# Tile 1's attention tail placed among gate products in a sandwich block on Trainium2

## The chip, the cores and the metric

The kernel runs on the 8 cores of one Trainium2 chip. Each core takes 256 of the 2048 rows of x (two tiles of 128, called tile 0 and tile 1 here) and computes them to the end; the cores exchange nothing. The metric is the device time of the slowest core in microseconds (us).

## The reference, cut to what matters

```python
qkv = einsum('bsc,cf->bsf', x, Wqkv) + bqkv       # x: (1, 2048, 1024) after a layer norm; d = 256
attn = softmax(einsum('bqd,bkd->bqk', q, k) / sqrt(d))
out = einsum('bqk,bkd->bqd', attn, v)
x = x + layernorm(out @ Wo + bo)                   # Wo: 256 x 1024
up, gate = layernorm(x) @ W_up.T, silu(layernorm(x) @ W_gate.T)   # 2752 x 1024
x = x + layernorm((gate * up) @ W_down.T)
```

## The kernel before

All arithmetic is float32. A product on TensorE (PE) is split: an operand is a *high* part (a rounding copy, made on ScalarE, ACT) plus a *low* part (the rest, a subtraction on VectorE, DVE), and `three` (L896) issues high x high, high x low and low x high. So each operand of a product passes ACT and then DVE, and a PE step waits for the low part of its input.

The order of every engine's queue is written out by hand; semaphores join the queues. SP issues all loads, POOL (GpSimd) computes the reciprocal roots of the norms (`rstd`, L365) and some low parts.

Attention weights the normed rows of x, not v: for each of the two tiles, `weigh_rows(q, t)` (L1007) adds the product of the transposed probabilities of row tile t with 128 rows of x, in two halves of 512 columns, to two banks of PSUM; 16 row tiles make tile q's weighted sum. What follows is called here the tail of tile q. ACT scales the sum by the softmax denominator (`scale_output`, L531); PE transposes it, eight blocks of 128 (`output_columns`, L1019); PE multiplies by wv, eight products of 512 columns and eight of 256 (`project_values`, L1028, matmuls L1034 and L1036); ACT and DVE add the parts (`value_out`); PE transposes the result, two blocks (`value_columns`, L1039); PE multiplies by Wo, twelve matmuls (`project_output`, L1043). `attention_norms` (L802) on DVE adds the bias, takes the first norm (statistics, POOL's root, one pass), adds x, and takes the second norm in the same way; PE transposes the normed rows (`normed_columns`, L1053), and ACT and DVE split them.

PE's order (L1062 to L1087) is 8 row tiles of tile 0, with the transposes of the last probability blocks of tile 0 and those of tile 1 among them, 8 of tile 1, 8 of tile 0, and 8 of tile 1 with tile 0's tail among these; then tile 1's tail by itself with tile 0's normed columns, and then the gate products.

The feed-forward part runs over groups (c, q): c counts chunks of 512 hidden columns. A group's weights are four *items* of 1 MB, and a group needs 4 x 4 sets of `three` (`gate_up`, L1089). Items pass eight slots: SP loads one when its slot is free (for the first eight, when the row tiles of x in that memory are done, `pv1_done`, L337), ACT casts it (`item_high`, L558), DVE subtracts (`item_low`, L828). `EARLY_ITEMS` (4) items come before wo's load in SP's queue. Group (0, 0) uses items 0 to 3 and tile 0, (1, 0) items 4 to 7, then (0, 1) and (1, 1) use the same items with tile 1. ACT's order is at L580 to L601, DVE's at L853 to L875.

At the end DVE forms y times its root plus x1 for each half, and ACT adds the shift (minus the mean times the root) and gives the half to SP for the store.

Of the kernel before, what the change touches and what calls it, by code (L numbers as in the profile page):

```python
# [24 lines left out]
P = 128  # L25
# [39 lines left out]
EARLY_ITEMS = 4  # L65
FIRST_ROWS = 8
# [18 lines left out]
def transformer_block(nc, x, xt, wq, wkt, wv, wo, bqkv, bo, wffn, out):  # L85
# [48 lines left out]
    o_t = [at("o_t0", 192, [2, KC, P], F32R), at("o_t1", 144, [2, KC, P], F32R)]  # L134
# [55 lines left out]
    y_shift = tiny("y_shift", [QT])  # L190
# [99 lines left out]

    with nc.Block() as block:

        @block.sync
        def _(sp):
# [33 lines left out]
            for n in range(ITEMS):  # L328
# [19 lines left out]
        def _(pool):  # L348
# [42 lines left out]
            pool.wait_ge(wv_highed, 1)  # L391
            pool.tensor_tensor(wv_sb[:, :, LOW, :], wv_raw[:, :, LOW, :], wv_sb[:, :, HIGH, :].bitcast(F32), ALU.subtract).then_inc(wv_lowed, 1)
# [8 lines left out]
        def _(act):  # L401
# [115 lines left out]
            row_high(11)  # L517
            probs_high(0, 1)
            row_high(12)
            probs_high(0, 2)  # L520
            row_high(13)
            exponentials(1)
            probs_high(0, 3)
            row_high(14)
            row_high(15)
            act.wait_ge(wv_loaded, 16)
            act.copy(wv_sb[:, :, HIGH, :], wv_raw[:, :, LOW, :]).then_inc(wv_highed, 1)
            for g in range(BLOCKS):
                probs_high(1, g)

            def scale_output(q):  # L531

                act.wait_ge(sum_inverted, q + 1)
                act.wait_ge(pv1_done, TILES) if q else act.wait_ge(pv0_done, 1)
                for h in range(HALF):
                    act.activation(o_sb[q][:, cols(h, BANK)], ps[:, 4 + 2 * q + h, :], ACT.Copy, scale=inv_sum[:, q:q + 1]).then_inc(o_copied, 1)

            def output_columns(q):
                for h in range(HALF):
                    act.wait_ge(ot_ready, HALF * q + h + 1)  # L540
                    act.copy(o_t[q][:, HIGH, 4 * h:4 * h + 4, :], spread(h, 4)).then_inc(ot_high, 1)
# [11 lines left out]
            def normed_columns(q):  # L553
                for h in range(HALF):
                    act.wait_ge(nt_ready, HALF * q + h + 1)
                    act.copy(n_t[q][:, HIGH, 4 * h:4 * h + 4, :], spread(h, 4)).then_inc(nt_high, 1)
# [37 lines left out]
            normed_columns(0)  # L594
            item_high(6)
            item_high(7)
            for gi in range(len(GROUPS)):
                gate(gi)
                for n in SPLIT_AFTER.get(gi, ()):
                    item_high(n)  # L600
                if gi == 1:  # L601
                    normed_columns(1)
                hidden_columns(gi)
            for n in range(30, ITEMS):
                item_high(n)


            for q in range(QT):
                act.wait_ge(y_shift_done, q + 1)
# [6 lines left out]
        def _(dve):  # L616
# [163 lines left out]
            for g in range(BLOCKS):  # L780
# [6 lines left out]
            def output_columns(q):  # L787
                for h in range(HALF):
                    dve.wait_ge(ot_high, HALF * q + h + 1)
                    low(o_t[q][:, LOW, 4 * h:4 * h + 4, :], spread(h, 4), o_t[q][:, HIGH, 4 * h:4 * h + 4, :]).then_inc(ot_low, 1)  # L790
# [11 lines left out]
            def attention_norms(q, during_first, during_second):  # L802
# [10 lines left out]
                dve.tensor_scalar(x1[q][:], x1[q][:], norm_a[q].moments[:, 0:1], norm_a[q].rstd[:], ALU.subtract, ALU.mult).then_inc(x1_step, 1)  # L813
                dve.wait_ge(res_loaded[q], 16)
                dve.wait_ge(x1_step, 2 * q + 1)
                dve.tensor_tensor(x1[q][:], x1[q][:], x_res[:], ALU.add).then_inc(x1_step, 1)
                dve.wait_ge(x1_step, 2 * q + 2)
# [3 lines left out]
                dve.tensor_scalar(x_res[:], x1[q][:], norm_l[q].moments[:, 0:1], norm_l[q].rstd[:], ALU.subtract, ALU.mult).then_inc(n_done, 1)  # L821

            def normed_columns(q):
                for h in range(HALF):
                    dve.wait_ge(nt_high, HALF * q + h + 1)
                    low(n_t[q][:, LOW, 4 * h:4 * h + 4, :], spread(h, 4), n_t[q][:, HIGH, 4 * h:4 * h + 4, :]).then_inc(nt_low, 1)
# [28 lines left out]
            output_columns(0)  # L855
# [4 lines left out]
            attention_norms(0, lambda: output_columns(1), lambda: value_out(1))  # L860
            value_columns(1)
            normed_columns(0)
            item_low(4)
            attention_norms(1, lambda: item_low(5), lambda: None)
            item_low(6)
            hidden(0)
            for gi in range(len(GROUPS)):
                if gi == 1:
                    item_low(7)
                    normed_columns(1)  # L870
# [9 lines left out]
            for q in range(QT):  # L880
# [7 lines left out]
                dve.scalar_tensor_tensor(out=y_shift[:, q:q + 1], in0=norm.moments[:, 0:1], scalar=-1.0, in1=norm.rstd[:],  # L888
                                         op0=ALU.mult, op1=ALU.mult).then_inc(y_shift_done, 1)
                for h in range(HALF):  # L890
# [4 lines left out]
        def _(pe):  # L895
# [166 lines left out]
            for t in range(FIRST_ROWS):  # L1062
                weigh_rows(0, t)
                if t in (0, 2):
                    transpose_probs(0, 2 + t // 2)
# [147 lines left out]
```

## Time and profile before

| | us |
|---|---|
| median of 3 runs | 347.3 (345.75 to 385.93) |
| profiled execution | 348.27 |
| its span on the slowest core (core 1) | 346.2 |
| spans of the eight cores | 337.3 to 346.2 |
| PE busy on core 1 | 321.7 (93%) |
| DVE, ACT, POOL busy on core 1 | 198.5, 145.1, 44.2 |

All times below are of this profiled execution, on core 1 where no other is named, in us from the start of its span. A busy share counts instructions from their start to their modelled end; matmuls overlap, so the time from start to start is what one costs in a stream. The granted clock (PEclk, 1.00 is full speed) says how fast PE was allowed to run.

### The profile page before, as it was taken

How to read it: one execution, taken by the hardware profiler on the slowest of the kernel's cores; microseconds unless marked ns; L12 is line 12 of the kernel's file. 1: busy time of each engine (PE TensorE's matmuls, PEld its weight loads, DVE VectorE, ACT ScalarE, POOL GpSimd, SP SyncE). 2: the span in 40 equal slices, each digit the busy share in tenths (PEclk: the TensorE clock that was granted, in tenths of full speed). 3: DMA queues.
4: the chain of work that ended last, by engine and by line, in shares of the span. 5: the costliest groups of instructions: out<-in, count | busy, mean ns of one | idle time of the engine just before them, and what ended most of it. 6: DMA issues, size and time to landing. Idle time of an engine off the chain costs nothing.

```text
span 346.2 us, 3728 instructions; the slowest of 8 cores (337.3 to 346.2 us)
## 1 busy us (share of the span) xinstructions
PE 321.7 (93%) x1512; PEld 266.1 (77%) x1512; DVE 198.5 (57%) x246; ACT 145.1 (42%) x160; POOL 44.2 (13%) x49
## 2 busy tenths in 40 slices
PE   7699998759999999689999999999999999999992
PEld 6688887538888887468888888888888988887781
DVE  3477957774989834778541589266271578402102
ACT  2657446707943543462111566264351565400101
POOL 1636332710050000003000000000000000000000
PEclk9699999978999999899999999999999999999997
DMA  7997999700608456410005992570823976300101
GB/s 167 261 304 251 263 259 317 244 3 0 221 23 307 178 213 249 146 62 2 0 0 193 297 373 108 211 275 3 303 120 116 351 261 245 121 0 0 62 0 61
DMA packets 13089, 56.87 MB, mean 164 GB/s; under 512 B 1424, under 2 KB 3472, under 8 KB 8976
## 3 DMA queue, kind: packets, MB, share of 16 engines
q1 hardware_dynamic: 13072, 56.63, 49.1%
q8 instruction: 12, 0.20, 0.2%
q14 instruction: 5, 0.04, 0.0%
HBM read 55.58 MB, written 1.05 MB: 164 GB/s over the span
## 4 chain that ended last, share of the span: by engine, by line
PE 80%; DMA 8%; DVE 5%; ACT 3%; issue 1%; SPq 0%; POOL 0%; DVEq 0%; ACTq 0%; POOLq 0%
PE ps L897 25%; PE ps L899 24%; PE ps L898 24%; DMA xt_raw<-xt 4%; DMA wq_raw<-wq 2%; PE ps L903 2%; PE ps L923 2%; DMA wo_raw<-wo 2%; PE ps L1114 1%; DVE scalars L629 1%; PE ps L1034 1%; DVE rows_low L641 1%; DVE xt_low L276 1%; DVE wo_low L621 1%; ACT xt_high L424 1%
## 5 line engine op out<-in xcount | busy, mean ns | idle before, releaser
L621 DVE TENSOR_TENSOR w_low<-w_raw,w_high 128x2048 fp32r<-128x2048 f32 (+1 forms) x33 | 74.3, 2256 | 27.3 <-ACT w_high L561 27.2
L561 ACT CAST w_high<-w_raw 128x2048 fp32r<-128x2048 f32 (+1 forms) x33 | 62.1, 1887 | 54.9 <-DMA w_raw<-wffn 54.9
L897 PE MATMUL ps<-w_high,n_t 128*128 128x512 f32 (+1 forms) x176 | 68.7, 390 | 0.0
L899 PE MATMUL ps<-w_high,n_t 128*128 128x512 f32 (+1 forms) x176 | 67.8, 385 | 0.0
L898 PE MATMUL ps<-w_low,n_t 128*128 128x512 f32 (+1 forms) x176 | 67.7, 384 | 0.0
L899 PEld LDWEIGHTS ps<-w_high,n_t 128*128 128x128 f32 x176 | 33.0, 188 | 6.4
L897 PEld LDWEIGHTS ps<-w_high,n_t 128*128 128x128 f32 x176 | 33.1, 188 | 6.2 <-DVE w_low L621 0.2
L898 PEld LDWEIGHTS ps<-w_low,n_t 128*128 128x128 f32 x176 | 33.1, 188 | 6.0
L897 PE MATMUL ps<-w_high,h_t 128*128 128x512 f32 x88 | 35.2, 400 | 0.0
L898 PE MATMUL ps<-w_low,h_t 128*128 128x512 f32 x88 | 34.3, 390 | 0.0
L899 PE MATMUL ps<-w_high,h_t 128*128 128x512 f32 x88 | 34.3, 390 | 0.0
L367 POOL TENSOR_TENSOR scalars<-scalars 128x1 f32<-128x1 f32 x6 | 3.1, 512 | 232.0 <-DVE scalars L886 174.2
L897 PE MATMUL ps<-xt_high,g_t 128*128 128x512 f32 x48 | 20.5, 426 | 6.7 <-DVE xt_low L276 4.0
L898 PE MATMUL ps<-rows_low,probs_t 128*128 128x512 f32 x64 | 25.0, 390 | 0.0
L629 DVE BATCH_NORM_STATS2 scalars<-rows_raw 128x6 f32<-128x512 f32 x32 | 20.3, 675 | 4.4 <-DMA rows_raw<-x 4.3
L897 PEld LDWEIGHTS ps<-w_high,h_t 128*128 128x128 f32 x88 | 16.5, 187 | 5.7 <-issue 2.5
L884 DVE BATCH_NORM_STATS2 scalars<-ps 128x6 f32<-128x512 f32 x4 | 2.7, 694 | 31.2 <-PE ps L899 31.2
L575 ACT CAST h_t<-ps 128x512 fp32r<-128x512 f32 x10 | 5.8, 583 | 34.7 <-PE ps L1114 34.7
L898 PE MATMUL ps<-xt_low,g_t 128*128 128x512 f32 x48 | 19.6, 408 | 0.0
L899 PE MATMUL ps<-xt_high,g_t 128*128 128x512 f32 x48 | 19.5, 405 | 0.0
L612 ACT ACTIVATE x<-z_sb,scalars 128x512 f32<-128x512 f32 x4 | 2.7, 714 | 39.7 <-DVE z_sb L891 39.7
L899 PEld LDWEIGHTS ps<-w_high,h_t 128*128 128x128 f32 x88 | 16.5, 188 | 3.5
(143 smaller groups left out, 510.3 us busy)
## 6 DMA issues: line engine op xcount, KB each, us to landing
w_raw<-wffn SPq DMA_DIRECT2D x31, 1024.0 KB, 7.2
rows_raw<-x SPq DMA_DIRECT2D x14, 512.0 KB, 13.9
xt_raw<-xt SPq DMA_DIRECT2D x12, 512.0 KB, 12.1
w_raw<-wffn SPq DMA_DIRECT2D x2, 768.0 KB, 7.6
rows_raw<-x SPq DMA_DIRECT2D x4, 256.0 KB, 4.5
wq_raw<-wq SPq DMA_DIRECT2D x2, 512.0 KB, 8.8
wkt_raw<-wkt SPq DMA_DIRECT2D x2, 512.0 KB, 11.5
xt_first_raw<-xt SPq DMA_DIRECT2D x4, 256.0 KB, 13.6
```

The costliest lines, as they stand in the source:

```text
L276: engine.tensor_tensor(xt_low[i][:], xt_raw[i][:], xt_high[i][:].bitcast(F32), ALU.subtract).then_inc(xt_lowed[name], 1)
L424: act.copy(xt_high[j % RING][:], xt_raw[j % RING][:]).then_inc(xt_highed, 1)
L561: act.copy(w_high[s][:, 0:item_cols(n)], w_raw[s][:, 0:item_cols(n)]).then_inc(w_highed, 1)
L575: act.copy(h_t[c][:, HIGH, :, cols(q)], spread(2 + gi % 2, 4)).then_inc(ht_high, 1)
L621: return dve.tensor_tensor(dst, src, high.bitcast(F32), ALU.subtract)
L629: dve.bn_stats(x_stats[:, t % (2 * TPB), h, :], rows_raw[:, t, cols(h, BANK)]).then_inc(x_stats_done, 1)
L641: dve.scalar_tensor_tensor(out=rows_low[:, t, :], in0=rows_raw[:, t, :], scalar=x_moments[:, 0, t:t + 1], in1=rows_high(t).bitcast(F32), o ...
L897: pe.matmul(dst, stat(HIGH), mov(HIGH), start=first, stop=False)
L898: pe.matmul(dst, stat(HIGH), mov(LOW), start=False, stop=False)
L899: return pe.matmul(dst, stat(LOW), mov(HIGH), start=False, stop=last)
L903: last = pe.transpose(ps[:, bank, cols(j)], src[:, cols(first + j)], ident[:])
L923: pe.matmul(ps[:, 4 + d, 0:OWN], wq_high[:, k, cols(d)], xt_own(part, k), start=part == HIGH and k == 0, stop=False)
```

## The change

PE's row tiles go 8 (tile 0), 4 (tile 1), 8 (tile 0), 12 (tile 1). The last two transposes of tile 1's probabilities move into tile 1's first four row tiles, and the transposes and splits of its probabilities go ahead of several row splits on ACT and DVE. The last eight row tiles of tile 1 are done one half of the columns at a time. Tile 0's tail stands between the two row tiles after its sum and the first half; tile 1's tail begins behind that half and goes on between pieces of group (0, 0). For this the transposes, the projection and the normed columns are issued by halves.

The low part of wv moves from POOL to DVE. The first norm's subtraction and the sum with x become one pass by halves that leaves out the shift by the mean; the second norm does not see that shift, and the shift is added to the one at the kernel's end. Two items instead of four come ahead of wo; items 2 and 3 follow it, and items 4 to 7 are cast and lowered at other places of ACT's and DVE's order. Item slots 4 to 7 wait for the second half's row tiles.

```diff
-EARLY_ITEMS = 4
-FIRST_ROWS = 8
+EARLY_ITEMS = 2
+SHARED_ROWS = 8
+FIRST_ROWS = (8, 4)
...
-    o_t = [at("o_t0", 192, [2, KC, P], F32R), at("o_t1", 144, [2, KC, P], F32R)]
+    o_t = [at("o_t0", 192, [2, KC, P], F32R), probs_t[1][:, :, 0:KC, :]]
...
+    def rows_given_up(s):
+        return 2 * s + 2 + (1 if 2 * s + 2 > SHARED_ROWS else 0)
...
-                    sp.wait_ge(pv1_done, 2 * s + 2)
+                    sp.wait_ge(pv1_done, rows_given_up(s))
...
-            pool.wait_ge(wv_highed, 1)
-            pool.tensor_tensor(wv_sb[:, :, LOW, :], wv_raw[:, :, LOW, :], wv_sb[:, :, HIGH, :].bitcast(F32), ALU.subtract).then_inc(wv_lowed, 1)
...
             exponentials(0)
             probs_high(0, 0)
-            row_high(11)
             probs_high(0, 1)
-            row_high(12)
             probs_high(0, 2)
-            row_high(13)
             exponentials(1)
             probs_high(0, 3)
+            row_high(11)
+            row_high(12)
+            row_high(13)
+            probs_high(1, 0)
+            probs_high(1, 1)
             row_high(14)
+            probs_high(1, 2)
+            probs_high(1, 3)
             row_high(15)
...
-            scale_output(0)
-            output_columns(0)
+            scale_output(0, 0)
+            scale_output(0, 1)
+            output_columns(0, 0)
+            output_columns(0, 1)
             act.wait_ge(wo_loaded, 16)
             act.copy(wo_high[:], wo_raw[:]).then_inc(wo_highed, 1)
             value_out(0)
+            item_high(2)
             value_columns(0)
+            item_high(3)
+            scale_output(1, 0)
+            output_columns(1, 0)
+            scale_output(1, 1)
+            normed_columns(0, 0)
+            normed_columns(0, 1)
+            output_columns(1, 1)
             item_high(4)
-            scale_output(1)
-            output_columns(1)
-            item_high(5)
             value_out(1)
             value_columns(1)
-            normed_columns(0)
+            item_high(5)
             item_high(6)
             item_high(7)
...
             weigh(1, 0)
-            weigh(1, 1)
             probs_low(0, 3)
             row_low(6)
+            weigh(1, 1)
+            row_low(7)
             weigh(1, 2)
-            row_low(7)
+            probs_low(1, 0)
             weigh(1, 3)
-            for g in range(BLOCKS):
-                probs_low(1, g)
+            row_low(8)
+            probs_low(1, 1)
+            row_low(9)
+            probs_low(1, 2)
+            probs_low(1, 3)
+            for t in range(10, TILES):
+                row_low(t)
             invert_sum(0)
             invert_sum(1)
-            for t in range(8, TILES):
-                row_low(t)
+            dve.wait_ge(wv_highed, 1)
+            low(wv_sb[:, :, LOW, :], wv_raw[:, :, LOW, :], wv_sb[:, :, HIGH, :]).then_inc(wv_lowed, 1)
...
-                dve.tensor_scalar(x1[q][:], x1[q][:], norm_a[q].moments[:, 0:1], norm_a[q].rstd[:], ALU.subtract, ALU.mult).then_inc(x1_step, 1)
...
-                dve.tensor_tensor(x1[q][:], x1[q][:], x_res[:], ALU.add).then_inc(x1_step, 1)
...
+                    dve.scalar_tensor_tensor(out=x1[q][:, cols(h, BANK)], in0=x1[q][:, cols(h, BANK)], scalar=norm_a[q].rstd[:],
+                                             in1=x_res[:, cols(h, BANK)], op0=ALU.mult, op1=ALU.add).then_inc(x1_step, 1)
...
+            item_low(2)
+            attention_norms(0, lambda: None, lambda: output_columns(1, 0))
+            normed_columns(0, 0)
+            normed_columns(0, 1)
+            output_columns(1, 1)
+            item_low(3)
+            value_out(1)
             value_columns(1)
-            normed_columns(0)
             item_low(4)
-            attention_norms(1, lambda: item_low(5), lambda: None)
-            item_low(6)
-            hidden(0)
+            item_low(5)
+
+            def during_last_sum():
+                item_low(6)
+                hidden(0)
+
+            attention_norms(1, during_last_sum, lambda: item_low(7))
...
+                dve.tensor_tensor(y_shift[:, q:q + 1], own_shift[:, q:q + 1], res_shift[:, q:q + 1], ALU.add).then_inc(y_shift_done, 1)
...
-                act.wait_ge(y_shift_done, q + 1)
+                act.wait_ge(y_shift_done, 2 * q + 2)
...
+            for t in range(FIRST_ROWS[0]):
+                weigh_rows(0, t)
+                if t in (0, 2):
+                    transpose_probs(0, 2 + t // 2)
+                if t >= 6:
+                    transpose_probs(1, t - 6)
+            for t in range(FIRST_ROWS[1]):
+                weigh_rows(1, t).then_inc(pv1_done, 1)
+                if t < 2:
+                    transpose_probs(1, 2 + t)
+            for t in range(FIRST_ROWS[0], TILES):
+                last = weigh_rows(0, t)
+            last.then_inc(pv0_done, 1)
+
+
+            weigh_rows(1, 4).then_inc(pv1_done, 1)
+            weigh_rows(1, 5).then_inc(pv1_done, 1)
+            output_columns(0, 0)
+            output_columns(0, 1)
+            weigh_rows(1, 6).then_inc(pv1_done, 1)
+            weigh_rows(1, 7).then_inc(pv1_done, 1)
+            project_values(0, 0)
+            project_values(0, 1)
+            for t in range(8, 11):
+                weigh_rows(1, t, (0,))
+            value_columns(0)
+            for t in range(11, 13):
+                weigh_rows(1, t, (0,))
+            project_output(0)
+            for t in range(13, TILES):
+                last = weigh_rows(1, t, (0,))
+            last.then_inc(pv1_done, 1)
+            for t in range(8, TILES):
+                weigh_rows(1, t, (1,)).then_inc(pv1_done, 1)
+                if t == 9:
+                    output_columns(1, 0)
+            normed_columns(0, 0)
+            project_values(1, 0)
+            normed_columns(0, 1)
+
+
+            gate_up(0, 0, 0, (0, 1))
+            output_columns(1, 1)
+            gate_up(0, 0, 0, (2, 3))
+            gate_up(1, 0, 0, (0,))
+            project_values(1, 1)
+            gate_up(1, 0, 0, (1, 2))
+            value_columns(1)
+            gate_up(1, 0, 0, (3,))
+            gate_up(2, 0, 0, (0,))
+            project_output(1)
+            gate_up(2, 0, 0, (1, 2, 3))
+            gate_up(3, 0, 0)
...
+                    if gi == 1 and i == 3:
+                        gate_up(n, q, c, (0, 1))
+                        normed_columns(1, 0)
+                        normed_columns(1, 1)
+                        gate_up(n, q, c, (2, 3))
```

## Rows read from the trace of the kernel before

**Rows 1.** The page's busy line: time, share of the span, instructions.

```profile
PE 321.7 (93%) x1512; PEld 266.1 (77%) x1512; DVE 198.5 (57%) x246; ACT 145.1 (42%) x160; POOL 44.2 (13%) x49
```

**Rows 2.** Stretches: length; busy (instructions) by engine; PEclk, DMA share, GB/s.

```profile
140.00:151.50 11.50, 7.32 (x35) 5.62 (x34) 7.52 (x14) 5.48 (x9) 1.49 (x4) 0.85 0.28 92
...
177.70:339.50 161.80, 161.80 (x738) 133.16 (x736) 72.84 (x56) 58.02 (x50) 0.74 (x2) 1.00 0.46 163
```

**Rows 3.** PE's waits: for whom, total us, times, longest.

```profile
PE ps L903 <- DVE a_sb L794: 1.1, 2, 0.9
...
PE ps L903 <- DVE x_res L821: 0.3, 1, 0.3
```

**Rows 4.** Timeline of PE, 111 to 152: start, us, line, operation, [idle before].

```profile
111.15 0.39 PE L897 MATMUL ps<-rows_high_b,probs_t 128*128 128x512 f32 x1
...
122.03 0.39 PE L897 MATMUL ps<-rows_high_b,probs_t 128*128 128x512 f32 x1
...
124.75 1.03 PE L903 MATMUL ps<-ident,o_sb 128*128 128x128 f32 x8
...
125.54 0.48 PE L897 MATMUL ps<-rows_high_b,probs_t 128*128 128x512 f32 x1
...
128.36 1.98 PE L1034 MATMUL ps<-wv_sb,o_t 128*128 128x512 f32 x8
...
131.13 0.40 PE L897 MATMUL ps<-rows_high_b,probs_t 128*128 128x512 f32 x1
...
139.75 0.39 PE L899 MATMUL ps<-rows_high_b,probs_t 128*128 128x512 f32 x1
...
141.55 1.09 PE L903 MATMUL ps<-ident,o_sb 128*128 128x128 f32 x8 [1.42 <-ACT o_sb L536]
...
144.21 3.38 PE L1034 MATMUL ps<-wv_sb,o_t 128*128 128x512 f32 x8 [1.56 <-DVE o_t L621]
...
149.75 0.44 PE L903 MATMUL ps<-ident,a_sb 128*128 128x128 f32 x2 [0.92 <-DVE a_sb L794]
...
151.55 0.50 PE L897 MATMUL ps<-wo_high,a_t 128*128 128x512 f32 x1
```

**Rows 5.** The same on core 5, tile 1's value projection.

```profile
143.36 2.11 PE L1034 MATMUL ps<-wv_sb,o_t 128*128 128x512 f32 x8 [1.56 <-DVE o_t L621]
```

**Rows 6.** Timeline of DVE: row lows, wo's low, attention norms.

```profile
102.17 9.84 DVE L641 SCALAR_TENSOR_TENSOR rows_low<-rows_raw,scalars,rows_high_b 128x1024 fp32r<-128x1024 f32 x8
...
130.17 2.29 DVE L621 TENSOR_TENSOR wo_low<-wo_raw,wo_high 128x2048 fp32r<-128x2048 f32 x1 [2.87 <-ACT wo_high L585]
...
138.81 0.69 DVE L808 TENSOR_TENSOR x<-ps,bo_sb 128x512 f32<-128x512 f32 x1 [0.60 <-PE ps L899]
...
160.89 0.82 DVE L813 TENSOR_SCALAR x<-x,scalars 128x1024 f32<-128x1024 f32 x1 [0.71 <-POOL scalars L369]
...
161.81 1.23 DVE L816 TENSOR_TENSOR x<-x,x_res 128x1024 f32<-128x1024 f32 x1
...
165.53 0.81 DVE L821 TENSOR_SCALAR x_res<-x,scalars 128x1024 f32<-128x1024 f32 x1 [0.93 <-POOL scalars L369]
```

**Rows 7.** Timeline of SP's queue: wo's load.

```profile
122.22 0.33 SPq L331 DMA_DIRECT2D wo_raw<-wo  x1
```

**Rows 8.** Timeline of ACT: wo's cast and the end.

```profile
128.22 1.91 ACT L585 CAST wo_high<-wo_raw 128x2048 fp32r<-128x2048 f32 x1 [1.76 <-DMA wo_raw<-wo]
...
342.33 1.33 ACT L612 ACTIVATE x<-z_sb,scalars 128x512 f32<-128x512 f32 x2 [20.69 <-DVE z_sb L891]
```

**Rows 9.** The item slots on core 5, 100 to 160: loads.

```profile
DMA to landing us min/median/max: 5.2/7.1/8.8
```

**Rows 10.** Timeline of POOL: adds and roots of the norms.

```profile
141.42 0.56 POOL L369 TENSOR_TENSOR scalars<-scalars 128x1 f32<-128x1 f32 x1
...
147.85 0.19 POOL L367 TENSOR_TENSOR scalars<-scalars 128x1 f32<-128x1 f32 x1 [5.88 <-DVE scalars L637]
...
158.11 2.12 POOL L367 TENSOR_TENSOR scalars<-scalars 128x1 f32<-128x1 f32 x1 [9.44 <-DVE scalars L637]
```

More of the change, by code:

```diff
@@ L527, in _, with scale_output, output_columns @@
             act.copy(wv_sb[:, :, HIGH, :], wv_raw[:, :, LOW, :]).then_inc(wv_highed, 1)
-            for g in range(BLOCKS):
-                probs_high(1, g)
-            def scale_output(q):
+            def scale_output(q, h):
                 act.wait_ge(sum_inverted, q + 1)
[L534 to L541, printed above, removed]
+                if q == 0:
+                    act.wait_ge(pv0_done, 1)
+                else:
+                    act.wait_ge(pv1_done, SHARED_ROWS + 1 if h == 0 else TILES + 1)
+                act.activation(o_sb[q][:, cols(h, BANK)], ps[:, 4 + 2 * q + h, :], ACT.Copy, scale=inv_sum[:, q:q + 1]).then_inc(o_copied, 1)
+            def output_columns(q, h):
+                act.wait_ge(ot_ready, HALF * q + h + 1)
+                act.copy(o_t[q][:, HIGH, 4 * h:4 * h + 4, :], spread(h, 4)).then_inc(ot_high, 1)
             def value_out(q):
@@ L551, in value_columns, with normed_columns @@
                     act.activation(a_t[q][:, HIGH, d, :], ps[:, 3, cols(d)], ACT.Identity, bias=bqkv_sb[:, 2, d:d + 1]).then_inc(at_high, 1)
[L553 to L556, printed above, removed]
+            def normed_columns(q, h):
+                act.wait_ge(nt_ready, HALF * q + h + 1)
+                act.copy(n_t[q][:, HIGH, 4 * h:4 * h + 4, :], spread(h, 4)).then_inc(nt_high, 1)
             def item_high(n):
@@ L773, in _, with output_columns @@
             weigh(1, 0)
-            weigh(1, 1)
             probs_low(0, 3)
             row_low(6)
+            weigh(1, 1)
+            row_low(7)
             weigh(1, 2)
-            row_low(7)
+            probs_low(1, 0)
             weigh(1, 3)
-            for g in range(BLOCKS):
-                probs_low(1, g)
+            row_low(8)
[5 more added lines that the diff above has]
+                row_low(t)
             invert_sum(0)
             invert_sum(1)
-            for t in range(8, TILES):
-                row_low(t)
[L787 to L790, printed above, removed]
+            dve.wait_ge(wv_highed, 1)
+            low(wv_sb[:, :, LOW, :], wv_raw[:, :, LOW, :], wv_sb[:, :, HIGH, :]).then_inc(wv_lowed, 1)
+            def output_columns(q, h):
+                dve.wait_ge(ot_high, HALF * q + h + 1)
+                low(o_t[q][:, LOW, 4 * h:4 * h + 4, :], spread(h, 4), o_t[q][:, HIGH, 4 * h:4 * h + 4, :]).then_inc(ot_low, 1)
             def value_out(q):
@@ L854, in _ @@
                 item_low(n)
-            output_columns(0)
+            output_columns(0, 0)
+            output_columns(0, 1)
             dve.wait_ge(wo_highed, 1)
@@ L1005, in _, with weigh_rows @@
             scores(BLOCKS - 1, 1, range(7, 8))
-            def weigh_rows(q, t):
+            def weigh_rows(q, t, halves=range(HALF)):
                 if t % TPB == 0:
@@ L1013, in weigh_rows @@
                     pe.wait_ge(s_scaled, QT * (BLOCKS - 2 + q) + QT)
-                for h in range(HALF):
+                for h in halves:
                     last = three(ps[:, 4 + 2 * q + h, :], lambda p: probs_t[q][:, p, t, :],
@@ L1095, in gate_up @@
                 pe.wait_ge(w_lowed, n + 1)
-                for kk in range(4):
+                if n == 0 and q == 0:
+                    pe.wait_ge(y_copied, HALF)
+                if n in (0, 1) and q == 0:
+                    pe.wait_ge(nt_low, n + 1)
+                for kk in kks:
                     k = 4 * part + kk
@@ L1130, in _ @@
                         pe.wait_ge(h_done, before[-1] + 1)
-                    gate_up(n, q, c)
-                    if gi == 1 and i == 2:
-                        normed_columns(1)
-                    if gi > 0 and i == 1:
+                    if gi == 1 and i == 3:
+                        gate_up(n, q, c, (0, 1))
+                        normed_columns(1, 0)
+                        normed_columns(1, 1)
+                        gate_up(n, q, c, (2, 3))
+                    else:
+                        gate_up(n, q, c)
+                    if i == 1:
                         hidden_columns(gi - 1)
```

107 lines of the change are left out of this document (45 added, 62 removed).

## The prediction

> **What bounds the kernel now.** I first read the page's busy line: TensorE (PE) is busy for 321.7 of 346.2 us [rows 1], so at most some 24 us can be had without taking matmuls away, and the change takes none away: every product, transpose and weight load of before is still there, in another order. The table by stretches says where the idle time is [rows 2]: from 177.7 to 339.5 us PE is busy without a gap at a granted clock of 1.00. In the 11.5 us from 140.0 to 151.5 it is busy for 7.32, at a mean clock of 0.85. PE's waits [rows 3], with the brackets of its timeline [rows 4], name four in that place: 1.42 for the scaled output, 1.56 for its transposed low part, 0.92 for the value sum, 0.3 for the normed rows. All are steps of tile 1's attention tail, one after the other, with nothing between them. The rest of PE's waiting lies ahead of the weighted sums, where the diff moves nothing.
>
> The timeline of PE gives the price [rows 4]. The last weighted-sum matmul starts at 139.75; in a stream they start 0.227 apart (48 matmuls from 111.15 to 122.03), so the work ends at 139.98. The first product of tile 1's output projection starts at 151.55: **11.57 us**. The same work of tile 0, among other work, took 0.79 for eight transposes (124.75 to 125.54) and 2.77 for the value projection (128.36 to 131.13). The stretch holds two times eight transposes, one projection and two transposes more (a quarter of 0.79): 1.58 + 2.77 + 0.20 = 4.55. So 11.57 - 4.55 = **7.0 us** are idle time and slow clock: eight projections took 3.38 here and 1.98 at 128.36. On core 5 the same eight took 2.11 behind the same 1.56 us wait [rows 5]: there the clock had not fallen, and about 1.3 us less is to be had.
>
> **The change, part by part.** *Row order 8, 4, 8, 12.* A row tile of one query tile is 48/8 = 6 matmuls, 10.88/8 = 1.36 us. Four row tiles of tile 1 move behind tile 0's second half, so that ends at 122.03 - 5.44 = 116.6. PE gains nothing by it; tile 0's tail starts 5.4 us earlier and finds 12 row tiles of cover. The price is VectorE's cover: its eight last row lows took 9.84, or 1.23 each, and ended at 112.0 [rows 6]. The first is wanted at 111.15 - 5.44 = 105.7 and the last at 115.2. Two now go ahead among tile 1's probability lows; I put the last at about 111.6, so 3.6 us are left, and I cost it at nothing. If VectorE is later than that, each microsecond costs one. *wv's low on VectorE* is a subtraction of wo's shape, 2.29 us [rows 6], done near 114.4; its reader, the projection, now stands at 122.9 (116.6 + two row tiles 2.7 + eight transposes 0.8 + two row tiles 2.7). Nothing.
>
> *Tile 0's tail.* The projection runs from 122.9 to 125.6; three half row tiles of 0.68 follow, so the value transposes stand at 127.7; two more halves, and the output projection stands at 129.3. Three things must be there. wo's load was issued at 122.22, behind tile 0's sum, and landed 6.0 later, when its cast began at 128.22 [rows 7, 8]. Issued at 116.7 it is there at 122.7; cast 1.91 and low 2.29 [rows 6, 8] end at 127.0, the value sum behind it at 127.4: 0.3 us in hand. Then the columns: from value transposes to output projection took 1.80 in the bare chain (149.75 to 151.55), and now 0.25 + 1.37 of other work lie between, so 0.2 us of wait. But item 2's cast stands in ScalarE's queue just ahead of those columns, and its load is now issued behind tile 1's sixth row tile, at 119.5, and behind wo in SP's queue. Items landed in 5.2 to 8.8 us [rows 9], so at 124.7 to 128.3. With the median 7.1 the cast (1.91) ends at 128.5 instead of 128.1. Wait of PE: 0.2 to 2.3; I take **0.6**, by the median.
>
> *Tile 0's norms.* The output projection takes 2.7, to 132.6. Item 2's low is done by then. From the second bias sum to the first root's end it took 138.81 to 141.98, 3.2 us [rows 6, 10]; from the first norm pass to the second norm 160.89 to 165.53, 4.6, of which the passes 0.82 and 1.23 become two half passes of the shape of half a row low, 1.3 together: 3.9. With 0.5 for the first normed half and 0.2 to start, the normed rows are there about 7.8 us after the projection. PE has three halves, two halves, four transposes and six halves of cover, 11 x 0.68 + 0.4 = 7.9. So 0 of wait, with 0.1 in hand. One operation is new between the last statistics and the norm: the low of tile 1's first output columns, 0.69 at most. No row shows POOL's root running under one that reads PSUM, so it costs POOL between 0 and 0.7, and PE up to 0.5; I take 0 (the row nearest to it is the add of 0.19 with VectorE at rest [rows 10]) and keep the 0.5 for the range. The Trainium skill, "SBUF — State Buffer", section "Who interferes with whom", says that a VectorE instruction with at most one SBUF input does not contend with GpSimd, while one with two does; by it this term is 0. The 2.12 us at 158.11 fit its second half; no row here shows its first.
>
> *Tile 1's tail among gate quarters.* Nine gate sets of 0.68 (6.1 us) now stand between its steps, where 7.0 us were lost. From transposes to projection the bare chain took 144.21 - 141.55 = 2.66 with eight transposes, so about 2.0 with four, and three gate sets, 2.05, now stand there: 0.1 of wait. I count 0.1 before the second transposes (they want the second half's normed low), and 0.1 before tile 1's output projection (1.80 of chain against 0.2 + 1.37 of work). Before group (0, 1) eight transposes and their splits want 2.66 and find 0.79 + 0.09 + 1.37: 0.3, taking off that PE stood still ahead of the 2.66. Together **0.6**. The gate items there are early: 2 and 3 are cast and lowered by 148, and wanted from 150. Returning from transposes to matmuls costs 0.48 - 0.39 = 0.09 (the matmul at 125.54 against its neighbours); five such returns: **0.5**.
>
> *Tile 1's norms.* POOL's add took 2.12 at 158.11, while VectorE took an item's low, and 0.19 at 147.85 [rows 10]. The change puts such a low (item 7) behind the second statistics too, so that norm is up to 1 us later. The normed rows of tile 1 are then ready at about 168.2 and wanted at 168.8: nothing, with 0.6 in hand. *The end.* A sum of one column now stands between the first half's result and the second's on VectorE, and both output halves on ScalarE (342.33) wait for it [rows 8]: 0.2, bounded by nothing below and 0.4 above. The other shift arithmetic is off the path.
>
> **Sum.** The stretch gives 7.0, and tile 0's short wait for its value sum another 0.2 [rows 3]: 7.2. Against it 0.6 + 0.6 + 0.5 + 0.2 = 1.9. Net 5.3 us: the profiled execution, 348.27 us (span 346.2 and 2.1 around it), would take 343.0. The median of the runs shown, 347.3, is 0.3% below that execution, so I forecast 347.3 - 5.3 = **342.0 us**. From 177.7 on nothing changes: the items are loaded as slots come free, and PE pulls them.
>
> **Rivals.** A, all waits are hidden: only the returns and the end cost, 7.2 - 0.7 = 6.5, **340.8 us**. For it speaks that most slacks above are positive; against it that the slowest core may be one whose clock had not fallen, with 1.3 less to win. B, a transfer is late: item 2 or wo lands at the long end of its range, in front of the value columns in ScalarE's queue. At 8.8 PE waits 2.3 instead of 0.6, which is 343.7; wo 1.7 late as well holds the value sum by 1.4: **343.7 to 345.1**. For it: landings in this stage differ by 3.6 us [rows 9]; against it: the load has only wo before it. C, slower: PE stops so often between small steps, from 140 to 158 us, that the clock falls and stays down. Eight projections at the lower level took 3.38 against 1.98; 18 us of work at a 1.7-fold price are 12.6 us more, so 342.0 + 12.6 = **354.6**. It decides when the waits come to those of before, 1.4 and 1.6 in a row; mine are 0.6 at most, and on core 5 even the old ones left the clock up. D, the change does not bite: row lows or probability transposes hold PE in the weighted sums for what is won later, and the time stays at **347**.
>
> **Chances.** The forecast 0.62, A 0.16, B 0.14, C 0.04, D 0.04. About 2% is what a measurement of this kernel can tell from no change: 340.35 us or less is faster by that. The forecast lies 1.7 us above it and A 0.5, and the runs shown differ by 0.4%; a third of A and a sixth of the forecast give faster 0.16. C gives slower 0.04, the rest is within: 0.80. The range takes the forecast, A with that spread and the near half of B: 339.5 to 344.5.
>
> **What would show it.** In the profile after: tile 0's weighted sums end 5.4 us earlier; PE's waits for the scaled output, its low part and the value sum of tile 1 are gone, and the clock stays at 1.00 through that stretch; the wait that is left is for the value columns of tile 0, behind item 2's cast; group (0, 1) starts 5 to 6 us earlier and that distance stays to the end. I am wrong if PE waits over 1 us for row lows between 100 and 116, for normed rows near 140, or for an item of group 0.

## The result, and the profile after

The changed kernel took 341.67 us (median of 4, 341.15 to 354.37) against 347.42 for the kernel before (median of 4) in the same sitting: a ratio of 0.984, 95% interval 0.981 to 0.987. The forecast of 342.0 was 0.3 us off. A second sitting on another chip (the control run below) gave 0.983, interval 0.980 to 0.986. The profiled execution took 341.15 us, with a span of 339.4, and core 1 is the slowest core again, so its rows can be set against those of before. Some executions, and all on two of the four chips that the later runs landed on, showed a lower mean granted clock whatever the kernel (0.89 to 0.97 by core in the profiled ones on those two chips), so the ratios leave such times out, and from those two chips I use only waits, and distances that this did not touch.

Line numbers are those of the changed kernel: `three` issues its matmuls at L932 to L934, transposes are L938, the value projection is L1072. Core 1 where no other is named. The page's busy line, the answer to [rows 1]:

```profile
PE 319.8 (94%) x1512; PEld 265.0 (78%) x1512; DVE 201.1 (59%) x253; ACT 145.5 (43%) x160; POOL 39.5 (12%) x48
```

PE has the same 1512 instructions. The windows view in four stretches (weighted sums with tile 0's tail; tile 1's tail; its norms; the rest), with columns as in [rows 2]:

```profile
116.00:139.60 23.60, 23.54 (x114) 19.19 (x113) 15.58 (x21) 10.25 (x12) 1.49 (x4) 1.00 0.45 161
139.60:154.00 14.40, 14.40 (x73) 11.59 (x73) 9.22 (x11) 9.27 (x11) 0.00 (x0) 1.00 0.85 285
154.00:171.20 17.20, 17.01 (x82) 13.87 (x81) 14.87 (x21) 5.34 (x7) 5.34 (x4) 1.00 0.00 0
171.20:332.60 161.40, 161.40 (x736) 132.88 (x734) 72.29 (x57) 58.07 (x50) 0.74 (x2) 1.00 0.47 163
```

Tile 1's tail now stands in a stretch where PE is busy 14.40 of 14.40 us at a clock of 1.00, against 7.32 of 11.50 at 0.85 before. PE's timeline, as in [rows 4]; a bracket would name a wait, and there is none:

```profile
118.53 1.03 PE L938 MATMUL ps<-ident,o_sb 128*128 128x128 f32 x8
119.32 0.48 PE L932 MATMUL ps<-rows_high_a,probs_t 128*128 128x512 f32 x1
119.63 0.40 PE L933 MATMUL ps<-rows_low,probs_t 128*128 128x512 f32 x1
...
122.14 1.07 PE L1072 MATMUL ps<-wv_sb,o_t 128*128 128x512 f32 x4
...
127.01 0.38 PE L938 MATMUL ps<-ident,a_sb 128*128 128x128 f32 x2
...
128.38 0.40 PE L934 MATMUL ps<-rows_high_b,probs_t 128*128 128x512 f32 x1
128.84 0.47 PE L932 MATMUL ps<-wo_high,a_t 128*128 128x512 f32 x1
...
135.06 0.60 PE L938 MATMUL ps<-ident,o_sb 128*128 128x128 f32 x4
135.41 0.48 PE L932 MATMUL ps<-rows_high_b,probs_t 128*128 128x512 f32 x1
...
139.98 1.17 PE L1072 MATMUL ps<-wv_sb,probs_t 128*128 128x512 f32 x4
...
143.54 0.63 PE L938 MATMUL ps<-ident,o_sb 128*128 128x128 f32 x4
...
146.06 1.07 PE L1072 MATMUL ps<-wv_sb,probs_t 128*128 128x512 f32 x4
...
148.84 0.38 PE L938 MATMUL ps<-ident,a_sb 128*128 128x128 f32 x2
...
150.21 0.40 PE L934 MATMUL ps<-w_high,n_t 128*128 128x512 f32 x1
150.58 0.51 PE L932 MATMUL ps<-wo_high,a_t 128*128 128x512 f32 x1
```

Four 512-column products take 1.07 to 1.17, the full-clock price, where eight took 3.38 before. A bracket counts only what lies behind the modelled end of the matmul before, and the shortest are left out, so short waits have to be read from start to start: from 128.38 to 128.84 it is 0.46, where a matmul in a stream takes 0.23. I call the excess, 0.23 here, a pause. The waits view of PE on core 5 shows what is left there (for whom, total us, times, longest):

```profile
PE ps L932 <- DVE a_t L817: 1.2, 1, 1.2
PE ps L1130 <- DVE h_sb L862: 0.5, 1, 0.5
PE ps L932 <- DVE n_t L634: 0.2, 1, 0.2
```

On core 1 only the last of these stands. The wait for the value columns (a_t) in this view is 1.2 here, 0.7 and 0.3 on two other cores and nothing on five.

To keep chance in the program's start out of it, I measure below a distance **D**, from the first weighted-sum matmul to the transposes of the second hidden block. Before it was 96.72 on core 1, 95.17 to 97.72 over the eight cores; after it is 90.63, and 90.63 to 91.85. Core 1's span is thus 86.51 + 96.72 + 162.97 before and 85.74 + 90.63 + 163.03 after: 6.09 us came from D, 0.77 from an earlier start, which no edit aims at, and the rest gave back 0.06.

### The profile page after: what moved, and what is told of

It is laid out like the page before. It is cut to its first block, busy times and chain, and to the rows that moved or that the text cites. A ratio compares the mean times of both kernels' runs of the same rounds, so it can differ in the third digit from the quotient of the medians.

```text
span 339.4 us, 3748 instructions; the slowest of 8 cores (334.6 to 339.4 us)
## 1 busy us (share of the span) xinstructions
PE 319.8 (94%) x1512; PEld 265.0 (78%) x1512; DVE 201.1 (59%) x253; ACT 145.5 (43%) x160; POOL 39.5 (12%) x48
## 4 chain that ended last, share of the span: by engine, by line
PE 82%; DMA 7%; DVE 4%; ACT 2%; SPq 2%; issue 1%; POOL 0%; POOLq 0%; DVEq 0%; ACTq 0%
PE ps L932 26%; PE ps L934 25%; PE ps L933 25%; DMA xt_first_raw<-xt 4%; DMA xt_raw<-xt 3%; PE ps L938 2%; PE ps L1130 1%; DVE scalars L642 1%; PE ps L1072 1%; DVE rows_low L654 1%; DVE xt_low L277 1%; ACT xt_high L427 1%; PE ps L1074 1%; SPq L314 0%; SPq L310 0%
## 5 line engine op out<-in xcount | busy, mean ns | idle before, releaser
L932 PE MATMUL ps<-w_high,n_t 128*128 128x512 f32 (+1 forms) x176 | 69.1, 392 | 0.2 <-DVE n_t L634 0.2
L934 PE MATMUL ps<-w_high,n_t 128*128 128x512 f32 (+1 forms) x176 | 67.8, 385 | 0.0
L932 PEld LDWEIGHTS ps<-w_high,n_t 128*128 128x128 f32 x176 | 33.1, 188 | 6.5 <-DVE n_t L634 0.6
L934 PEld LDWEIGHTS ps<-w_high,n_t 128*128 128x128 f32 x176 | 33.0, 188 | 6.4
L932 PE MATMUL ps<-w_high,h_t 128*128 128x512 f32 x88 | 35.2, 400 | 0.0
L372 POOL TENSOR_TENSOR scalars<-scalars 128x1 f32<-128x1 f32 x6 | 5.0, 834 | 252.4 <-DVE scalars L917 166.5
L934 PE MATMUL ps<-w_high,h_t 128*128 128x512 f32 x88 | 34.3, 390 | 0.0
L932 PE MATMUL ps<-xt_high,g_t 128*128 128x512 f32 x48 | 20.5, 426 | 6.1 <-DVE xt_low L277 4.0
L932 PEld LDWEIGHTS ps<-w_high,h_t 128*128 128x128 f32 x88 | 16.5, 187 | 5.7 <-issue 2.5
L934 PE MATMUL ps<-xt_high,g_t 128*128 128x512 f32 x48 | 19.5, 407 | 0.0
L934 PEld LDWEIGHTS ps<-w_high,h_t 128*128 128x128 f32 x88 | 16.5, 188 | 3.5
```

Of the source, the lines that this page charges most:

```text
L372: pool.tensor_tensor(norm.var_eps[:], norm.moments[:, 1:2], eps[:, 0:1], ALU.add).then_inc(norm.eps_added, 1)
L932: pe.matmul(dst, stat(HIGH), mov(HIGH), start=first, stop=False)
L934: return pe.matmul(dst, stat(LOW), mov(HIGH), start=False, stop=last)
```

## The experiments

**Tile 1's tail bare again.** This keeps the new row order and undoes the gate pieces. Theory: the gain comes from the work between the tail's steps. Rival: the row order alone gives it.

```diff
-            gate_up(0, 0, 0, (0, 1))
             output_columns(1, 1)
-            gate_up(0, 0, 0, (2, 3))
-            gate_up(1, 0, 0, (0,))
             project_values(1, 1)
-            gate_up(1, 0, 0, (1, 2))
             value_columns(1)
...
             project_output(1)
+            gate_up(0, 0, 0)
+            gate_up(1, 0, 0)
```

> The changed kernel with tile 1's last steps run one after the other ahead of group (0, 0), as before the change; row order, norms and loads stay changed. My theory: what was gained is the filling of that place, so it is lost again. Bare waits, from the changed kernel's own rows: about 1.5 us for the second half's normed low, 1.6 from transposes to the projection's low part, 1.2 for the value sum, 1.7 for its columns: 6.0 together, plus up to 2 where the clock falls. From the first weighted sum to the second transposes of hidden columns (90.6 us on core 1 after the change, 96.7 before): 96.5 to 98.5. Time 347 to 349 us. Rival: the earlier tail of tile 0 and the shorter norms are the gain, and the gate pieces only move work: distance 91 to 92, time 342 to 343.

> Tile 1's last steps bare ahead of group (0, 0) again, a second time beside the changed kernel, since on the first chip the clock was low throughout and all runs were 12 us longer. The first look showed bare waits of 1.5, 1.4, 0.9 and 1.4 us, 5.2 together. My theory: 5.2 us and the clock that falls in them: 6 to 9 us slower than the changed kernel, distance 96.5 to 99, so no faster than the kernel before (0.995 to 1.01 of it). Rival: 91 to 92, 0.985 of before.

> Tile 1's last steps bare ahead of group (0, 0), a third time, for a time on a chip whose clock is not lowered throughout. My theory: 5.2 us of bare waits and the clock that falls in them, so 7.0 to 9.5 us more than the changed kernel's distance of 90.7, as in the second run: 97.7 to 100; time 1.00 to 1.01 of the kernel before. Rival: without a lowered clock elsewhere the clock stays up in these waits, and only the 5.2 us and the pipeline's refills are lost: distance 96 to 97, time 0.995 to 1.00 of before.

The first two runs took 362.5 us beside 359.5 for the kernel before, and 356.9 beside 353.7; both show the four waits below. The third took 348.4 us beside 345.65 for the kernel before: ratio 1.007, interval 1.004 to 1.010. D is 97.7 to 99.7, which is 7.0 to 9.0 more than the changed kernel's. Waits of PE on core 5 (the first four are the same on every core), and the window 138 to 150 on core 1:

```profile
PE ps L938 <- DVE n_t L634: 1.5, 1, 1.5
PE ps L1072 <- DVE probs_t L634: 1.4, 1, 1.4
PE ps L932 <- DVE a_t L817: 1.4, 1, 1.4
PE ps L938 <- DVE a_sb L812: 0.9, 1, 0.9
```

```profile
138.00:150.00 12.00, 7.29 (x22) 5.40 (x23) 8.21 (x8) 7.79 (x9) 0.00 (x0) 0.65 0.81 249
```

Four waits, 5.2 us, and a lower clock on top (0.65 in this window on core 1, 0.92 on core 4). The theory held, and more than that: without the gate pieces the new order loses to the old. Part of that is the 1.4 us ahead of the output projection (a_t): the old order has no wait there, as tile 0's normed columns stood in that place. That this is all of it is not shown.

**Row order 8, 8, 8, 8 with the gate pieces kept.** The other half undone: tile 0's tail starts four row tiles later, among tile 1's last half row tiles, and tile 1's first transposes come behind the last of these.

```diff
-FIRST_ROWS = (8, 4)
+FIRST_ROWS = (8, 8)
...
-            weigh_rows(1, 4).then_inc(pv1_done, 1)
-            weigh_rows(1, 5).then_inc(pv1_done, 1)
+            for t in range(8, 12):
+                weigh_rows(1, t, (0,))
             output_columns(0, 0)
```

> The changed kernel with 8 row tiles of tile 1 between tile 0's halves again (8, 8, 8, 8); tile 0's tail lies among the last eight row tiles of tile 1, which are done by halves, and the gate pieces stay between tile 1's steps. My theory: the gate pieces need tile 0's normed rows, which come 7.8 us after its output projection; only three halves and four transposes (2.5 us) are left as cover, so PE waits about 5.3 us for the normed rows: distance from the first weighted sum to the second hidden transposes 95.9, up to 97.5 if the clock falls in that wait; time 346.5 to 349 us. Rival: the gate pieces alone carry the gain, whatever the row order: 91, time 342.

> Row tiles 8, 8, 8, 8 with the gate pieces kept, a second time for a time on a chip whose clock is not lowered throughout. In the first look PE waited 4.9 to 5.3 us for tile 0's normed rows. My theory: that wait and up to 1 us of lower clock behind it: distance 95.9 to 97, time 0.995 to 1.00 of the kernel before. Rival: the wait drops the clock for longer, as the 5.2 us in pieces do when tile 1's tail is bare: 98 or more, time over 1.00 of before.

The first run took 361.1 us beside 359.5 for the kernel before, with a wait of 4.9 to 5.3 for tile 0's normed rows. The second took 349.3 beside 345.65: ratio 1.009, interval 1.006 to 1.012, D 97.9 to 98.9. Core 3: its wait (from the waits view), window and timeline:

```profile
PE ps L938 <- DVE x_res L840: 5.3, 1, 5.3
```

```profile
143.00:150.00 7.00, 6.80 (x28) 5.86 (x29) 2.05 (x5) 1.28 (x3) 0.00 (x0) 0.64 0.31 114
```

```profile
143.20 1.12 PE L938 MATMUL ps<-ident,x_res 128*128 128x128 f32 x4 [5.28 <-DVE x_res L840]
...
143.97 2.06 PE L1072 MATMUL ps<-wv_sb,probs_t 128*128 128x512 f32 x4
```

The wait came as expected, but I had put the clock at 1 us at most, and here the rival held: behind the gap four projections take 2.06 instead of 1.17, on all eight cores, and D is 2 to 3 us above what the wait alone gives. So each of these two parts of the change without the other is slower than the kernel before (1.007, 1.009), and together they are 0.984.

**Unused matmuls in the waits of the kernel before.** Rival to the idle account: most of the gain is the clock. Sixteen products whose result is never read keep PE busy in the three waits of tile 1's tail; everything else is the kernel before.

```diff
+            filler(6)
             output_columns(1)
+            filler(6)
             project_values(1)
+            filler(4)
             value_columns(1)
```

> The kernel before with sixteen idle matmuls (their results are not used) put into the waits of tile 1's attention tail: 6 before the output transposes, 6 before the value projection, 4 before the value transposes, so that TensorE does not stand still there. My theory: about 1.5 us of the 7 us in that place were the lower clock, on the cores where it fell; the filler hides in the waits (1.4, 1.6, 0.9) and keeps the clock: distance 95.2 to 95.7 on all cores (95.2 to 97.7 before), time 0 to 1.5 us below before. Rival: the gain of the change is mostly the clock: distance down to 92 or 93, time 343 to 344. Other rival: the filler delays the tail and gives nothing back: 96 or more everywhere.

PE's timeline on core 2, to be set against [rows 4]:

```profile
136.58 1.09 PE L903 MATMUL ps<-ident,o_sb 128*128 128x128 f32 x8
137.42 1.63 PE L1085 MATMUL ps<-wo_high 128*128 128x512 f32 x6
139.23 2.11 PE L1034 MATMUL ps<-wv_sb,o_t 128*128 128x512 f32 x8 [0.17 <-DVE o_t L621]
```

The eight projections take 2.11 instead of 3.38: the clock stayed up. D is 96.2 to 97.5, above the 95.2 to 95.7 that I expected, but the excess lies ahead of the edit: from the first weighted sum to tile 0's output transposes it is 39.3 to 40.3 at a granted clock of 0.93 to 0.96, where the kernel before has 38.2 at 1.00. From tile 0's output transposes to the second hidden transposes, with the clock at 1.00 on all eight cores, it is 56.95 to 56.98 on seven of them and 57.12 on core 2; the kernel before has 58.10, 58.48, 59.48, 58.08, 56.96, 56.95, 56.94 and 57.93. So the clock cost about 1 to 2 us on five cores and nothing on cores 4 to 6. On core 1 it is about 1.2 of the 1.5, and on core 2 about 2 of the 2.5, since on these two tile 0's value sum was late too. On cores 4 to 6 D still fell from 95.2 by 3.3 to 4.5 us in the changed kernel, which is idle time alone. The rival fell. The time, 352.7 beside 353.7, gives no verdict.

**Two passes instead of the folded norm.** Is the fold on the path?

```diff
-                    dve.scalar_tensor_tensor(out=x1[q][:, cols(h, BANK)], in0=x1[q][:, cols(h, BANK)], scalar=norm_a[q].rstd[:],
+                dve.tensor_scalar(x1[q][:], x1[q][:], norm_a[q].moments[:, 0:1], norm_a[q].rstd[:], ALU.subtract, ALU.mult).then_inc(x1_step, 1)
+                dve.tensor_tensor(x1[q][:], x1[q][:], x_res[:], ALU.add).then_inc(x1_step, 1)
```

> The changed kernel with the first norm as two full passes again (subtract and scale, then add x), the rest as changed. My theory: the norm chain of tile 0 had 0.1 us in hand (first normed half ends at 139.5 on core 1, PE takes it at 139.62), two passes took 0.75 us more than the folded one, so PE waits 0.6 to 0.7 for the normed rows: distance 91.2 to 91.4 on cores without the wait for the value columns. Rival: the fold is off the path, distance 90.6.

PE's wait for tile 0's normed rows, absent in the changed kernel, on core 1 (0.3 to 0.5 over the cores; the time, 355.1 beside 359.5, gives no verdict):

```profile
PE ps L938 <- DVE x_res L840: 0.5, 1, 0.5
```

From the first pass to the next statistics VectorE takes 2.11 instead of 1.45, 0.66 more, and 0.6 of that reaches PE. The bracket shows only part of it: from the last matmul of tile 0's output projection to the normed transposes it is 8.80 to 8.85 on the eight cores, start to start, and 8.20 in the changed kernel. So at most 0.1 us was in hand, as expected, and the fold is worth 0.6, not nothing.

**wv's low part back on GpSimd.** I thought its place indifferent; the rival was that it holds VectorE.

```diff
+            pool.wait_ge(wv_highed, 1)
+            pool.tensor_tensor(wv_sb[:, :, LOW, :], wv_raw[:, :, LOW, :], wv_sb[:, :, HIGH, :].bitcast(F32), ALU.subtract).then_inc(wv_lowed, 1)
...
-            low(wv_sb[:, :, LOW, :], wv_raw[:, :, LOW, :], wv_sb[:, :, HIGH, :]).then_inc(wv_lowed, 1)
```

> The changed kernel with the low part of wv on GpSimd again, the rest as changed. My theory: it is off the path on either engine; GpSimd takes 5.1 us from about 105.8, its reader stands at 122, distance 90.6 as after the change. Rival: its two inputs in SBUF contend with VectorE's row lows, which run without a gap from 103.6 to 110.9 with two SBUF inputs: then either GpSimd's instruction stretches past 5.1 us, or the row lows end up to 5.1 us later against 3.5 us in hand, and PE waits up to 1.6 us for row lows: distance up to 92.2.

Timelines of POOL, VectorE and PE on core 4:

```profile
98.90 4.65 POOL L397 TENSOR_TENSOR wv_sb<-wv_raw,wv_sb 128x2048 fp32r<-128x2048 f32 x1 [30.14 <-ACT wv_sb L536]
```

```profile
96.61 11.62 DVE L656 SCALAR_TENSOR_TENSOR rows_low<-rows_raw,scalars,rows_high_b 128x1024 fp32r<-128x1024 f32 x6
```

```profile
104.78 0.52 PE L932 MATMUL ps<-rows_high_b,probs_t 128*128 128x512 f32 x1 [1.25 <-DVE rows_low L656]
```

My theory fell. Six row lows take 11.62 instead of the 7.25 of the changed kernel, 4.37 more beside a GpSimd instruction of 4.65, and PE waits 0.7 to 1.2 us for row lows on all eight cores (the time, 354.3 beside 359.5, gives no verdict). In the kernel before, the same instruction was all but over when the gapless row lows began at 102.17 [rows 6]:

```profile
97.44 5.11 POOL L392 TENSOR_TENSOR wv_sb<-wv_raw,wv_sb 128x2048 fp32r<-128x2048 f32 x1 [23.18 <-ACT wv_sb L527]
```

The new order lets them meet, and wants the row lows 5.4 us sooner, so the move of wv is needed with it. The Trainium skill, "SBUF — State Buffer", section "Who interferes with whom", says that a VectorE instruction with two SBUF inputs contends with a GpSimd one that reads SBUF; both are of that kind here, and the trace agrees: the excess is nearly the whole GpSimd instruction.

**Item 2's cast behind the value columns**, with the changed kernel run again beside it. Is the value-columns wait due to the order of ScalarE's and VectorE's queues?

```diff
             value_out(0)
-            item_high(2)
             value_columns(0)
+            item_high(2)
```

(Item 2's low moves behind tile 0's normed columns on VectorE.)

> The changed kernel itself, unedited, beside the next three: 0.984 of the kernel before, distance from the first weighted sum to the second hidden transposes 90.6 to 91.9 us on every core, the spread being the wait for tile 0's value columns (0 to 1.2 us).

> The changed kernel with item 2's cast behind the cast of tile 0's value columns on ScalarE, and its low part between the second half's normed low and tile 1's second output low on VectorE. My theory: PE's wait for the value columns (0 to 1.2 us by core) comes from the cast standing in front of them behind a late load; it goes on every core, and at most 0.3 us of wait for tile 1's second output low comes in its place: distance 90.5 to 91.0 on all cores, time 0 to 0.7 us below the changed kernel. Rival: the wait is the columns' own chain, 1.8 us against 1.6 of cover, and stays; then the time rises by the new wait.

Beside it the changed kernel waits 0.3, 0.2 and 0.7 us for the value columns on three cores; here on none of the eight. What stays on all eight, in both, is a pause of 0.23 below any bracket, so that part is the columns' own chain. On the two cores with a clock of 1.00 all through D it is 90.94 and 90.97, against 90.75 and 90.71: PE now pauses 0.17 ahead of tile 1's second projection. The cause is shown; D is no shorter on these two cores, and the times, 348.1 us (346.8 to 351.4) against 350.4 (347.7 to 353.2), give no verdict.

**Both small waits taken away.** As the last one, with tile 1's normed transposes one gate set earlier, and the changed kernel run again beside it.

```diff
-                        gate_up(n, q, c, (0, 1))
+                        gate_up(n, q, c, (0,))
                         normed_columns(1, 0)
                         normed_columns(1, 1)
-                        gate_up(n, q, c, (2, 3))
+                        gate_up(n, q, c, (1, 2, 3))
```

> The changed kernel again, beside the next one: 0.98 to 0.99 of the kernel before; distance from the first weighted sum to the second hidden transposes 90.6 to 91.9 us on cores with an unlowered clock.

> The changed kernel with item 2's cast and low moved behind tile 0's value columns and the second half's normed low, as in the run before, and with the transposes of tile 1's normed rows one gate set earlier in item 7. My theory: the wait for the value columns (0 to 1.2 us by core) is gone, 0.23 us of wait for the second output low stands in its place, and the 0.2 us wait ahead of group (0, 1) goes, since the normed rows are ready 0.8 us before PE takes them: distance 90.6 to 90.8 on every core with an unlowered clock, the spread between cores gone; time 0 to 0.7 us below the changed kernel. Rival: the normed rows are not ready one set earlier, PE waits for them instead, and distance is 91.2 or more.

D is 90.50 to 90.55 on all eight cores and neither wait is left in a bracket; the changed kernel has 90.66 to 90.73 on seven and 91.13 on one. The ratios to the kernel before are 0.983 (0.980 to 0.987) and 0.983 (0.980 to 0.986): no version beats the change by anything that can be measured.

## Why the prediction was right, point by point

**Where the gain comes from.** Right. Tile 0's tail starts 5.45 us earlier, measured from the first weighted sum to its output transposes (38.24 before, 32.79 after; 5.44 predicted). The waits for the scaled output, its low part and the value sum are gone and the clock stays up. That the new row order and the gate pieces are both needed, which the sum assumed, is shown by the two experiments that undo one each.

**Size.** On core 1 I had 7.2 in the middle, less 0.6, 0.6 and 0.5: 5.5; measured 6.09, so 7.2 - 6.09 = 1.11 was lost again. The waits view names only 0.2 of that, but the pauses add up to 0.98 against 1.2: 0.23 ahead of 128.84, 0.12 ahead of the first gate set, 0.15 ahead of 143.54, 0.14 ahead of 150.58 and 0.34 ahead of group (0, 1), each ending 0.05 to 0.15 behind the low part that PE waits for. About 0.1 is left for the five returns between transposes and matmuls, where I had 0.5: this is the term that was mis-sized. A return does cost 0.09 (119.32 to 119.63 against 0.227 in a stream), but four transposes take 0.35 (135.06 to 135.41) where eight take 0.79 (118.53 to 119.32). So a group cut in two costs 2 x (0.35 + 0.09) = 0.88, and one uncut 0.79 + 0.09, the same. Over the eight cores D fell by 3.3 to 7.1, 5.2 on the mean. That the forecast of 342.0 is this near the measured time is thus partly luck: the slowest core gained more than the mean, and 0.77 at the start.

**VectorE's cover.** Right. VectorE's timeline, as in [rows 6]:

```profile
103.60 7.25 DVE L654 SCALAR_TENSOR_TENSOR rows_low<-rows_raw,scalars,rows_high_b 128x1024 fp32r<-128x1024 f32 x6
...
111.29 2.27 DVE L634 TENSOR_TENSOR wv_sb<-wv_raw,wv_sb 128x2048 fp32r<-128x2048 f32 x1
...
135.05 1.41 DVE L833 SCALAR_TENSOR_TENSOR x<-x,scalars,x_res 128x512 f32<-128x512 f32 x2 [0.94 <-POOL scalars L374]
...
137.94 0.64 DVE L634 TENSOR_TENSOR probs_t<-ps,probs_t 128x512 fp32r<-128x512 f32 x1
...
138.97 1.00 DVE L840 TENSOR_SCALAR x_res<-x,scalars 128x512 f32<-128x512 f32 x2 [0.38 <-POOL scalars L374]
...
163.45 2.24 DVE L634 TENSOR_TENSOR w_low<-w_raw,w_high 128x2048 fp32r<-128x2048 f32 x1
```

The last row low ends at 103.60 + 7.25 = 110.85 (111.6 predicted), and wv's low at 113.56 (near 114.4), well ahead of the projection at 122.14. But I costed the move of wv as if its place did not matter; on GpSimd it cost PE 0.7 to 1.2 in the experiment.

**The value columns.** The place and the cause were right: 0.6 predicted, of which 0.2 for the columns' own chain. The pause is 0.23 on the slowest core and on four others, where it is that chain alone (VectorE's a_t ends at 128.70, PE starts at 128.84); behind item 2's cast it is 0.5, 0.9 and 1.4 on three, 0.5 on the mean of eight, within the bounds of 0.2 to 2.3.

**Norms.** Right: no wait, and 0.1 in hand, as predicted; the first normed half ends 0.11 ahead of PE's transposes. POOL's timeline, as in [rows 10]:

```profile
138.11 0.19 POOL L372 TENSOR_TENSOR scalars<-scalars 128x1 f32<-128x1 f32 x1 [3.09 <-DVE scalars L650]
...
163.61 2.12 POOL L372 TENSOR_TENSOR scalars<-scalars 128x1 f32<-128x1 f32 x1 [3.09 <-DVE scalars L650]
```

The first add lies wholly under VectorE's low at 137.94, which reads PSUM and one SBUF operand, and takes 0.19 as with VectorE at rest: this is the term of 0 that no row of before could show. The second lies under item 7's low at 163.45, with two SBUF inputs, and takes 2.12. The Trainium skill, "SBUF — State Buffer", section "Who interferes with whom", says the same of both kinds, and now rows show each. The second norm of tile 1 was later by that, as predicted, and PE did not wait.

**Tile 1's waits.** Right in sum: 0.6 predicted in four places. Measured are the pauses of 0.15 ahead of the second transposes, 0.14 ahead of the output projection and 0.34 ahead of group (0, 1), 0.63 together, and none ahead of the second projection. The 0.12 ahead of the first gate set, a wait for tile 0's normed low, was not in the sum.

**The step that failed** is "from 177.7 on nothing changes". On five cores PE now waits 0.2 to 0.8 us for a hidden block (the L1130 row on core 5 above) where before one core did, 0.6. Those waits are ahead of the fourth or fifth hidden block, near 200 us. On core 2, where it is 0.8, the product of the hidden block (`h_sb`, 206.06) stands in VectorE's queue behind an item's low, which waited for the item's cast, which waited for its load:

```profile
203.25 2.29 DVE L634 TENSOR_TENSOR w_low<-w_raw,w_high 128x2048 fp32r<-128x2048 f32 x1 [1.20 <-ACT w_high L566]
```

```profile
201.30 1.91 ACT L566 CAST w_high<-w_raw 128x2048 fp32r<-128x2048 f32 x1 [1.58 <-DMA w_raw<-wffn]
```

So the loads set the pace there. That this comes of PE being there some 6 us earlier is not shown: with tile 1's tail bare PE was no earlier than before, and four cores waited 0.2 to 0.6 all the same; with 8, 8, 8, 8 none did. On the slowest core it cost nothing: the whole end gave back 0.06, where I had 0.2 for the shift sum.

**The rivals.** Waits all hidden (340.8) came nearest of them by its time, but the waits were not hidden: 0.98 of 1.2 was left on core 1. A late item 2 showed on three cores, by 1.2 us at most, and not on the slowest; the weighted sums held nobody up. The falling clock did not occur, and the bare-tail and 8, 8, 8, 8 runs show that it would have, with gaps of 1.5, 1.4 and 5.3 us. What these runs lost beyond their waits is 2 to 4 us, not the 12.6 that I gave it, since the clock did not stay down.

## What to carry to other kernels

A chain of short steps on three engines is hidden by splitting other work into pieces of the chain's step and putting them between, but only if that work is ready; here that took an earlier tail of the other tile as well, and either of the two without the other was slower than no change. Work out the slack of each helper engine in the stretch that loses cover, and ask which engine can hold another there: moving one subtraction off GpSimd was worth about 1 us of PE in the new order. Cutting a group of transposes in two cost nothing here. Read short waits from start to start, as a view of waits can leave them out. And when a stage gets faster, look past it at the loads that pace the next.

## What the runs showed of the hardware

The clock fell on some cores and not on others for the same short gaps: in the kernel before (1.42 and 1.56 us in a row) on five of eight, at a cost of about 1 to 2 us there. Behind a single gap of 5.3 us it fell on eight of eight, and behind four of 0.9 to 1.5 too. Filling the gaps with unused products kept it up on all. A GpSimd subtraction of 4.65 us held VectorE's two-input row lows for 4.37: one of them took 5.64 instead of 1.28.
